# Attention kernel: the value product in front of each tiled score chunk

**Profile.** One profiled execution on the slowest core, in us unless ns is written; L12 is line 12 of the kernel. 1 busy time (PEld: TensorE's weight loads), 2 busy tenths in 40 slices (PEclk: granted clock), 3 DMA queues, 4 the chain that ended last, 5 costly groups with the idle time before them and its releaser, 6 DMA issues.

```text
span 612.3 us, 13142 instructions
## 1 busy us (share of the span) xinstructions
PE 560.0 (91%) x5169; PEld 300.9 (49%) x5169; DVE 428.1 (70%) x1286; ACT 368.6 (60%) x455; POOL 150.0 (24%) x195
## 2 busy tenths in 40 slices
PE   5898999999999999999999999899999976869893
PEld 4343544555455455545555554455455434348641
DVE  7699777898789789878967787897973048213224
ACT  3674867666766766766776767666768814224321
POOL 6720098900000220000004310060010042700072
PEclk9999999999999999999999999999999988979997
DMA  4455023124431550105101010002210240124313
GB/s 107 136 118 125 1 83 111 42 35 66 57 60 36 82 166 2 40 14 147 54 2 41 2 40 14 28 3 39 71 28 3 59 149 9 52 77 121 87 47 90
DMA packets 46180, 37.45 MB, mean 61 GB/s; under 512 B 4904, under 2 KB 42024, under 8 KB 45928
## 3 DMA queue, kind: packets, MB, share of 16 engines
q1 hardware_dynamic: 34680, 21.57, 14.1%
q0 software_dynamic: 2768, 9.61, 6.8%
q10 hardware_dynamic: 8672, 5.45, 3.0%
HBM read 23.90 MB, written 12.06 MB: 59 GB/s over the span
## 4 chain that ended last, share of the span: by engine, by line
PE 75%; DVE 10%; issue 4%; POOL 4%; ACT 4%; DMA 2%; SPq 0%; ACTq 0%; DVEq 0%; POOLq 0%
PE psum L773 15%; PE psum L505 15%; PE psum L424 10%; PE psum L414 10%; PE psum L381 5%; DVE junk L434 5%; PE psum L1128 3%; POOL sorted_tokens L1031 2%; PE psum L391 2%; ACT work L849 2%; PE psum L1607 2%; PE psum L1045 2%; PE psum L519 2%; PE psum L1047 2%; PE psum L1145 1%
## 5 line engine op out<-in xcount | busy, mean ns | idle before, releaser
L434 DVE CUSTOM_DVE_ANT_0 junk<-psum,logits 128x512 bf16<-128x512 f32 x512 | 340.0, 690 | 72.3 <-PE psum L414 37.0
L849 ACT ACTIVATE work<-psum 128x1024 f32<-128x1024 f32 x256 | 251.5, 1021 | 89.2 <-PE psum L773 87.7
L773 PE MATMUL psum<-qd,kd 128*128 128x256 bf16 x1024 | 155.5, 273 | 2.2 <-ACT work L849 1.2
L505 PE MATMUL psum<-work,v_aug 128*9 128x256 f32 x2048 | 151.9, 379 | 0.7 <-ACT av_sb L838 0.7
L773 PEld LDWEIGHTS psum<-qd,kd 128*128 128x128 bf16 x1024 | 98.2, 98 | 53.8 <-issue 15.1
L414 PE MATMUL psum<-kd,qz 128*128 128x512 bf16 x286 | 109.1, 383 | 3.2 <-DVE row_max L434 2.4
L424 PE MATMUL psum<-kd,qz 128*32 128x512 bf16 x904 | 89.2, 384 | 6.5 <-DVE row_max L434 6.5
L505 PEld LDWEIGHTS psum<-work,v_aug 128*9 128x9 f32 x2048 | 51.9, 90 | 42.3 <-issue 2.3
L414 PEld LDWEIGHTS psum<-kd,qz 128*128 128x128 bf16 x286 | 27.8, 97 | 50.6 <-DVE row_max L434 39.0
L424 PEld LDWEIGHTS psum<-kd,qz 128*32 128x32 bf16 x904 | 23.7, 94 | 48.3 <-DVE row_max L434 27.4
L434 DVE DVE_READ_ACCUMULATOR2_ANT row_max<- 128x1 f32 x512 | 42.4, 83 | 0.0
(11 more groups left out here) (248 smaller groups left out, 543.6 us busy)
## 6 DMA issues: line engine op xcount, KB each, us to landing
qd<-q_parts SPq DMA_DIRECT2D x24, 96.0 KB
sorted_tokens<-zero_rows POOLq DMA_DIRECT2D x8, 256.0 KB, 4.9
kd<-L_ffn_gate_up_proj SPq DMA_DIRECT2D x1, 2048.0 KB, 9.9
kd<-sorted_tokens SPq DMA_DIRECT2D x8, 256.0 KB, 2.8
expert_outputs<-preT ACTq DMA_DIRECT2D x8, 256.0 KB, 2.3
k_parts<-work SPq DMA_DIRECT2D x6, 256.0 KB, 3.5
qd<-q_parts SPq DMA_DIRECT2D x24, 64.0 KB
k_parts<-kd POOLq DMA_DIRECT2D x6, 256.0 KB, 2.6
```

The lines of the kernel that those rows point to most:

```text
L434: dve.tensor_tensor_reduce(out=junk[:, c % 2, :], in0=psum[:, S1B + c % 2, :], in1=logits[:, t % 2, nt, half * CH:(half + 1) * CH], scale= ...
L505: mm = pe.matmul(avp[32 * j:32 * j + DH + 1, g % 2, :], v_aug[:, vb, m, g * GH + j, :], probs[:, g % 2, j, m, :], start=(m == 0), stop=(m ...
L773: mm = pe.matmul(s2p[:, m, :], kd[:, b, h, keys], qd[:, h, :], start=False, stop=True, skip_group_check=True)
L849: act.activation(probs[:, g % 2, h % GH, 4 * st:4 * st + 4, :], s2p[:, 4 * st:4 * st + 4, :], ACT.Exp).then_inc(exp_done, 1)
```

**Old kernel.**

- median of three runs: 612.93 us (612.8 to 613.42)
- profiled execution: 614.34 us, its span 612.3 us
- TensorE (PE) matmuls busy: 560.0 us, 91%
- VectorE (DVE) busy: 428.1 us, 70%
- ScalarE (ACT) busy: 368.6 us, 60%
- chunks of 128 columns, L414: 109.1 us busy, x286
- tiled chunks, L424: 89.2 us busy, x904
- key scores, L773: 155.5 us busy, x1024
- value products, L505: 151.9 us busy, x2048
- row maxima, L434: 340.0 us busy, x512, 690 ns each
- PE's share of the chain that ended last: 75%

**Task.**

```python
pre = silu(x @ Wpre + bpre)
logits = einsum('bnc,bmc->bnm', pre, pre) / sqrt(c)      # shared by all heads
score = einsum('bhnd,bhmd->bhnm', q, k) / sqrt(dh)
attn = softmax(pi[0] * logits[:, None] + score, axis=-1)
out = einsum('bhnm,bhmd->bhnd', attn, v)
```

**Patch.** In the second step of a head the value product of each pair is issued before the tiled chunk of that pair, and no longer behind it. The semaphore that tells ScalarE that a group's products are done is raised with the product itself, in front of the last tiled chunk. Nothing else differs.

```diff
                         for m in range(2 * (h % GH), 2 * (h % GH) + 2):
+                            mm = pe_values(pe, b if g else before(blk)[1], (g - 1) % GROUPS, m)
+                            if m % 8 == 7:
+                                mm.then_inc(av_done, 1)
                             if more:
                                 pe_score_chunk_tiled(pe, ahead, ah, 2 + m % 2)
-                            mm = pe_values(pe, b if g else before(blk)[1], (g - 1) % GROUPS, m)
-                        if h % GH == GH - 1:
-                            mm.then_inc(av_done, 1)
```

**Outcome.** Slower: a run takes 2.1% more time than it did.

The changed kernel takes 627.04 us (median of four runs, 626.43 to 628.4) against 613.17 for the kernel before beside it: a ratio of 1.0213, 95% interval 1.0171 to 1.0255, or 13.9 us slower. The profiled execution has a span of 624.6 us against 612.3.

What follows compares the result with a forecast made beforehand. The prediction took TensorE and VectorE to bind together, two 1.41 us PSUM-bank trips making each 2.82 us head. It summed 613 + 30 (about 70 heads x 0.43) - 5 (shorter tiled-chunk waits) = 638 us, range 630 to 646.

Steps and rivals of the forecast that it cites:

- nothing is added, and the loss is a wait at chunk 0: Plain head on TensorE: no work added or removed; ready for chunk 0 at 0.98 us, it waits till 1.41.
- the number of heads: Of 113 heads with tiled chunks about 40 hide the wait, leaving some 70, head 5 of a block in part.
- the length of the trip: Chunk 2 to next chunk 0 in the same PSUM bank: 1.41 us, filled exactly, so 0.43 us lost per head.
- the sum: Whole kernel: 613 + 30 - 5 = 638 us, the 30 being about 70 x 0.43.
- the gain against it: Tiled chunks wait 6.5 us for VectorE, 15 times; coming 0.43 later, they save about 5 us.
- The forecast's case on the other side: Next chunk 0 not held, tiled chunks' loads hiding behind value products: about 608 us; faster by over 0.2% given 0.03.

**Why the prediction was wrong in size, though right in direction.**

**The main cause of the loss is a wait of TensorE for a row maximum, 0.22 us in each plain head.** Each head has four score chunks: chunks 0 and 1 are matmuls with 128 columns of weights, chunks 2 and 3 are tiled in 32 columns and stand beside two value products. The chunks alternate between two PSUM banks, and the next chunk in a bank may start only when VectorE has taken the maximum of the last. In the trace of the changed kernel this trip, from the start of tiled chunk 2 to the start of the next head's chunk 0, takes 1.20 us: 0.44 till the maximum starts, 0.69 for it, 0.07 till the matmul. With the second value product in front of chunk 3 instead of behind it, TensorE has only 0.98 us of work for that time. Over the 63 heads with nothing else behind chunk 3, 0.56 us from chunk 3 to chunk 0 in place of 0.33 gives 14.7 us, more than the whole 13.9 us between the medians, as the change also has a small gain. When the maxima of both tiled chunks were taken over half of their columns in the changed order, the wait was gone, a head took 2.83 us again, as before the change (2.82), so the order by itself costs TensorE nothing, and the kernel took 607.61 us, where the unchanged one with whole maxima took 613.13.

**Right: nothing is added, and the loss is a wait at chunk 0.** The forecast said that the second product leaves the trip, that TensorE would be ready for chunk 0 after 0.98 us and would then idle. The idle time is there, 67 times from 80 to 480 us, and heads that end in four transposes don't have it (chunk 0 right behind them, 0.49 us after their start, as before).

**Right, near enough: the number of heads.** Some 70 were forecast, with a part of the wait in head 5 of a block, which ends in two small transposes. 63 heads go straight from chunk 3 to chunk 0, and 7 end in the two small transposes; these pay 0.24 us each, as much as the others and not a part, 1.7 us in all.

**Wrong, the term that was mis-sized: the length of the trip.** The forecast read it as 1.41 us, the distance from chunk 2 to chunk 0 in the trace before, and so priced a head at 1.41 less 0.98, or 0.43 us. That distance was TensorE's own work: the forecast itself added it up from a chunk, values, a chunk and values. That VectorE's side needed just as long was taken over without a row that showed it: between the end of the maximum, at 255.57, and chunk 0, at 255.84, lay 0.27 us, and the gap was 0.07 when TensorE really waited. So the price is 1.20 less 0.98, or 0.22 us, half of the forecast. With 14.7 and 1.7 us where the sum had 30, and 3.5 where it had 5, it gives 626; the median was 627.04. A small VectorE fill in front of chunk 2's maximum showed the slack: it made the end of the maximum 0.08 us later, which cost the old order nothing (614.03 against 614.36 us) and the new order 5.1 us (632.18 against 627.04).

**Right in kind, somewhat large: the gain against it.** About 5 us were to be saved where tiled chunks wait behind VectorE's extra work. By the profile's idle times these waits fell from 6.5 to 1.8 us. Counted from the distances between the starts of the matmuls, which also show a wait that the modelled end of the matmul in front covers, they fell from 8.0 to 4.5, by 3.5 us.

**The forecast's case on the other side was 608 us, if chunk 0 isn't held** because the loads of both tiled chunks hide. Nothing of the kind shortened the trip: chunk 0 was held. That 607.61 us came out with both maxima halved is no proof of that case, as VectorE had less to do in that run.

**Not foreseen: both banks are short.** From chunk 3 to chunk 1 TensorE also has only 0.98 to 0.99 us of work: the wait at chunk 0 hides that. With the maximum of chunk 2 alone halved, chunk 0 was free and chunk 1 waited instead, 1.20 us after chunk 3, and the kernel took 623.39 us. With only the second product moved, chunk 1 waited likewise, and at 633.73 us it was the slowest order tried, as there the tiled chunks also wait longer behind VectorE's extra work than before the change, 12.3 us against 8.0 counted from the starts.

**The clock had no part.** The mean granted clock was 0.983 before and 0.985 after, and 1.00 from 80 to 480 us in both, so at the level of 2.4 GHz where the change acts. The Trainium skill, "TensorE: Matmul & The Clock Gate", section "A second HAM failure mode: psum-queue depth-cycling", warns that short idles between groups of matmuls that cycle through PSUM banks can make the clock go back and forth. This trace has such idles, 67 of them from 80 to 480 us, and the clock didn't fall with them; the measurement decides here.

**What to carry to other kernels.**

A buffer used in turn has a trip that the consumer sets (here 1.20 us) and an interval that the producer's order leaves between two uses (here 1.41 for each of the four chunks of a head, then 0.98 for chunks 2 to 0 and 3 to 1). Work moved from between two uses of one buffer to somewhere else costs the trip less the interval left, where that is more than nothing, even when the total stays the same; spread the filler evenly between uses of the same bank, and check every bank, as one wait can hide the next. Before a distance between two instructions is taken for the length of a trip, see whether the later one was really held: a gap between the consumer's end and the producer's next start that is far longer than where the producer is known to wait (here 0.27 us against 0.07) is slack. And a profile's idle time in front of a pipelined matmul can miss a wait, since it counts from the modelled end of the matmul in front: here it showed a gain of 4.7 us where the starts showed 3.5.

**What the runs showed of the hardware.**

- From the end of a 128x512 maximum on VectorE (with its accumulator read) to the start of the matmul that waited for it: 0.06 to 0.07 us. From the start of a chunk to the start of its maximum on an idle VectorE: 0.44 us.
- A fill of 128x128 f32 took 0.17 us on VectorE, but put the following maximum's end off by only about 0.08 us, as the two overlap.
- Maxima that were both ready could start 0.61 us apart, though each is recorded over 0.69.
- A change from 128-column to 32-column or 9-column weights, or back, costs TensorE about 0.10 us (0.53 us from four key-score matmuls to whatever comes next in tiled form, 0.43 to 0.44 to an untiled chunk; 0.33 from a tiled chunk to an untiled matmul, 0.21 to 0.23 to a value product), and it is the same in both orders.
- An untiled chunk of 512 columns takes 0.21 to 0.23 us of TensorE from start to start. The Trainium skill, "TensorE: Matmul & The Clock Gate", section "Back-to-back issue gap", gives 518 cycles for 512 columns at 2.4 GHz for the gap of an isolated matmul, which is an estimate of 0.216 us, and the trace agrees.
